# A vision tokenizer with spectral layers: groups of 16 values of the channel tile padded to 17

## The diff under test

Each group of 16 values in the two channel tiles that are loaded (`act_in`) and the two stored activations (`act_out`) becomes a group of 17, the last of which no instruction of the tokenizer's computation reads; so elements of a quarter lie 68 bytes apart instead of 64. The buffer in memory grows in the same way (each run of 512 values becomes 544), and the transfers carry the unread values along. `act_out` is set to zero once at the start, so that they are defined. The access patterns of four kinds of instructions follow: ScalarE's write of the activation (first and middle passes), VectorE's transpose to pixels that reads it, and the convolution's weight loads (middle and last passes). The last pass's own writes to `act_out`, in runs of 512, stay.

```diff
+STEP = 17
...
-        act_d = nc.dram_tensor("act_scratch", (pairs, 4, C, 4, CH), F32).ap()
+        act_d = nc.dram_tensor("act_scratch", (pairs, 4, C, 4, 32 * STEP), F32).ap()
...
-        act_in = [sb(f"act_in{p}", [128, PX]) for p in range(2)]
+        act_in = [sb(f"act_in{p}", [128, 128 * STEP]) for p in range(2)]
...
-        act_out = [sb(f"act_out{p}", [128, PX]) for p in range(2)]
+        act_out = [sb(f"act_out{p}", [128, 128 * STEP]) for p in range(2)]
...
                 # channels(), first pass and middle passes
-                e.activation(act_out[q][:, :].rearrange("p (q x j r) -> p j q r x", q=4, x=32, j=4)[:, k],
+                e.activation(act_out[q][:, :].rearrange("p (q x s) -> p q s x", q=4, x=32)[:, :, 4 * k:4 * k + 4],
...
                 # pixels(), first pass and middle passes
                 e.transpose(act_px[k % 2][:, :].rearrange("p (q r x) -> p q r x", q=4, r=4),
-                            act_out[q][:, :].rearrange("p (q x j r) -> p j q r x", q=4, x=32, j=4)[:, k]).then_inc(px_ready, 1)
+                            act_out[q][:, :].rearrange("p (q x s) -> p q s x", q=4, x=32)[:, :, 4 * k:4 * k + 4]).then_inc(px_ready, 1)
...
                 # conv(), middle passes and last pass
-                taps = act_in[p][:, :].rearrange("p (x j r) -> p j r x", j=4, r=4)[:, j]
+                taps = act_in[p][:, :].rearrange("p (x s) -> p s x", s=STEP)[:, 4 * j:4 * j + 4]
...
             # VectorE, at the start
+            for p in range(2):
+                e.memset(act_out[p][:, :], 0.0)
```

## The program it belongs to

```python
h = layer_norm(x @ fc0_w + fc0_b, ln0_g, ln0_b)
h = jnp.transpose(h, (0, 3, 1, 2))
for i in range(LAYERS):                       # 4 layers, 32 channels
    w1 = w1r[i] + 1j * w1i[i]
    w2 = w2r[i] + 1j * w2i[i]
    x1 = spectral_conv(h, w1, w2)             # rfft2, mix 2 x 12 x 12 modes, irfft2
    x2 = jnp.einsum('bchw,oc->bohw', h, conv_w[i]) + conv_b[i][None, :, None, None]
    h = x1 + x2
    h = jnp.transpose(h, (0, 2, 3, 1))
    h = layer_norm(h, ln_g[i], ln_b[i])
    if i < LAYERS - 1:
        h = gelu(h)
    h = jnp.transpose(h, (0, 3, 1, 2))
h = jnp.transpose(h, (0, 2, 3, 1))
h = gelu(h @ fc1_w + fc1_b)
h = gelu(h @ fc2_w + fc2_b)
h = h @ fc3_w + fc3_b
```

## Where the time went without the edit

| what | us |
|---|---|
| time before, median of 3 runs | 7909.56 (7902.47 to 7911.64) |
| profiled execution, its own time | 7903.82 |
| its span in the trace | 7902.0 |
| PE busy (matmuls) | 6964.5 (88%) |
| PEld busy (weight loads) | 4423.1 (56%) |
| DVE busy | 4964.6 (63%) |
| ACT busy | 4612.9 (58%) |
| POOL busy | 1965.8 (25%) |
| one iteration of a middle pass (same VectorE multiply at 3013.85 and at 3029.99) | 16.14 |
| one iteration of the first pass (same bit guess at 502.49 and at 517.64) | 15.15 |

### Its profile

The page is one execution under the profiler, slowest core; times in us unless marked ns, Lnnn a source line. Parts: engine busy times, 40 slices in busy tenths (PEclk is TensorE's granted clock), DMA queues, the critical chain, the costliest instruction groups (busy, mean ns, idle before and its releaser), DMA issues. The chain is left out here.

```text
span 7902.0 us, 143273 instructions
## 1 busy us (share of the span) xinstructions
PE 6964.5 (88%) x38740; PEld 4423.1 (56%) x38740; DVE 4964.6 (63%) x7825; ACT 4612.9 (58%) x7617; POOL 1965.8 (25%) x7764
## 2 busy tenths in 40 slices
PE   7777789999899999899999889999999948888888
PEld 2222366767667677667677644444444425555555
DVE  7888757777667777667777533333333357777775
ACT  5666556666556666556666456666666634444443
POOL 3444223333223333133333112222222200000000
PEclk8888899999999999999999999999999968888888
DMA  3444456666556666556666511111111143322330
GB/s 80 93 93 93 131 161 148 148 151 152 161 153 147 150 150 152 168 144 147 151 152 149 172 48 44 44 44 45 49 44 44 38 115 84 70 69 69 77 92 5
DMA packets 716425, 835.02 MB, mean 106 GB/s; under 512 B 473032, under 2 KB 514120, under 8 KB 683464
## 3 DMA queue, kind: packets, MB, share of 16 engines
q1 hardware_dynamic: 716360, 834.23, 41.8%
HBM read 477.44 MB, written 356.58 MB: 106 GB/s over the span
## 5 line engine op out<-in xcount | busy, mean ns | idle before, releaser
L537 PEld LDWEIGHTS H<-sb_conv_block,sb_act_in 128*128 128x128 f32 x6144 | 1384.7, 310 | 194.7 <-DVE sb_unit L697 111.9
L537 PE MATMUL H<-sb_conv_block,sb_act_in 128*128 128x128 f32 x6144 | 1477.6, 389 | 9.1 <-DVE sb_unit L697 7.1
L964 POOL TENSOR_TENSOR sb_root_gap<-sb_rstd_all 128x32 f32<-128x32 f32 x640 | 152.5, 238 | 3824.3 <-DVE sb_rstd_all L691 2000.4
L626 ACT ACTIVATE sb_act_out<-sb_ut,sb_shift_col,sb_gain_col 128x512 f32<-128x512 f32 x768 | 964.0, 1257 | 30.2 <-DVE sb_ut L704 16.6
L709 DVE STREAM_TRANSPOSE sb_act_px<-sb_act_out 128x512 f32<-128x512 f32 x768 | 790.7, 1030 | 204.9 <-PE TP L557 203.9
L697 DVE TENSOR_TENSOR sb_unit<-H,sb_rstd_all 128x512 f32<-128x512 f32 x768 | 520.2, 677 | 426.3 <-POOL sb_rstd_all L976 426.3
L685 DVE TENSOR_REDUCE sb_var_all<-sb_square 128x16 f32<-128x528 f32 x768 | 515.9, 693 | 235.1 <-ACT sb_square L618 235.1
L904 DVE TENSOR_REDUCE sb_var_all<-sb_square 128x16 f32<-128x528 f32 x256 | 168.1, 698 | 754.2 <-ACT sb_square L855 754.2
L765 PEld LDWEIGHTS H<-sb_conv_block,sb_act_in 128*128 128x128 f32 x2048 | 465.8, 309 | 206.9 <-issue 148.0
L788 PE MATMUL M<-sb_dense,sb_fc_w 128*64 128x512 f32 x2048 | 524.5, 611 | 51.7 <-ACT sb_dense L862 46.6
L862 ACT ACTIVATE sb_dense<-M,sb_fc_shifted 128x512 f32<-128x512 f32 x512 | 324.3, 684 | 399.2 <-PE H L780 399.2
(11 more groups left out here) (285 smaller groups left out, 13189.5 us busy)
## 6 DMA issues: line engine op xcount, KB each, us to landing
act_scratch<-sb_act_out SPq DMA_DIRECT2D x1024, 256.0 KB, 4.0
sb_act_in<-act_scratch SPq DMA_DIRECT2D x256, 1024.0 KB, 7.9
spectrum_in<-sb_f_sb SPq DMA_DIRECT2D x512, 78.0 KB, 2.4
sb_x_in<-spectrum_in SPq DMA_DIRECT2D x48, 832.0 KB, 4.3
spectrum_out<-sb_y_sb SPq DMA_DIRECT2D x48, 832.0 KB, 4.5
sb_z_in<-spectrum_out SPq DMA_DIRECT2D x512, 78.0 KB, 6.5
blk_rows_b<-scan_rows SPq DMA_DIRECT2D x128, 260.0 KB, 6.5
blk_rows_bb<-scan_rows SPq DMA_DIRECT2D x128, 260.0 KB, 7.4
```

Source lines behind the costliest of these rows:

```text
L537: e.matmul(rows[:, r], taps[:, r], conv_block[:, :], start=(r == 0), stop=False, skip_group_check=True)
L626: e.activation(act_out[q][:, :].rearrange("p (q x j r) -> p j q r x", q=4, x=32, j=4)[:, k], ut[k % 2][:, :].rearrange("p (q r x) -> p q r ...
```

## Measured

The kernel now needs 0.67% more time.

The kernel became slower: 7961.9 us median (7944.06 to 7976.92, four runs) against 7909.9 before, a ratio of 1.0067 with a 95% interval of 1.0045 to 1.0088. The fastest of the four ran at a mean granted TensorE clock of 0.940, as the profiled execution of the kernel before did in 7903.82 us, so some 40 us of the loss come without a lower clock; the others ran at 0.933 to 0.936. The profiled execution took 7976.92 us, its span is 7975.1 us.

What follows compares the result with a forecast made beforehand. TensorE was taken to be at its limit in the middle passes, with a VectorE and GpSimd ring close behind; gains of 250, 70 and 155 us less about 4 for memsets made 470, so 7440 us, range 7360 to 7570.

Steps and rivals of the forecast that it cites:

- the premise that 64 bytes are a dear distance and 68 a cheap one: Convolution weight loads: distance, not scatter, is dear; at 68 bytes about 130 ns from 225, TensorE gains about 3 us an iteration.
- The rival that was named: Strided access costs the same beyond some distance; nothing shortens, bytes and unaligned rows slow stores: about 7950 us; same 0.03, slower 0.02.
- a ring: Middle passes: VectorE reduces, seeds, waits for GpSimd's Newton steps and goes on; 16.14 us per iteration, 192 iterations; sets the end.
- 16.14 less 1.3: Middle-pass iteration: 0.68 us from two pixel transposes and 0.6 us from waits for squares, taken as 1.3 us.
- VectorE's waits for squares: Middle passes: waits fed by TensorE, 0.63 us and one of 0.21, of which 0.6 count, would go.
- the wait of 2.22 us for GpSimd: Middle passes: VectorE's wait for GpSimd, 2.22 us, would stay.
- the middle passes: Term of the sum: 1.3 us times 192 iterations, 250 us gained.
- the last pass: Convolutions hold up the dense layers; 32 loads an iteration give 3 us, of which 2.4 count: 155 us gained.
- the first pass: VectorE with ScalarE sets the time: about 1.1 us of 15 gained for 64 iterations, 70 us.
- The memsets and the transfers: Costs against the gain: two memsets of the stored tile, about 4 us; 6% more bytes in transfers that are loaded ahead.

## Review

### Why the prediction was wrong

**The main cause of the outcome.** The three accesses that the change spreads from 64 to 68 bytes (the convolution's weight loads, VectorE's transpose to pixels, ScalarE's write of the activation) cost at 68 bytes what they cost at 64, and a little more: the loads took 314 ns instead of 310, the transpose 1052 instead of 1030, the write 1267 instead of 1257. With accesses 68 bytes apart and the transfers of before, the kernel took 7965.3 us against 7902.3 (ratio 1.0079); with the padded transfers and accesses 64 bytes apart it took 7916.1 us (1.0014). So the loss is in the instructions. An iteration of a middle pass takes 16.26 us instead of 16.14 (medians), about 22 us for 192 of them, and the busy time of the weight loads rose by 21.8 us there. TensorE is the busiest engine of those passes (3158.94 of 3396 us), and VectorE waits for it in front of its transposes as long as before (208 and 204 us in all), which points to the loads; no run lengthened one of the three accesses alone, so their shares are argued, not shown.

**The step that failed** is the premise that 64 bytes are a dear distance and 68 a cheap one: the prediction put a load at 68 bytes at about 130 ns of busy time, from 225, and it was 229. The premise rested on one comparison: weight loads of the mixing stage that read values 52 bytes apart took 198 ns in the mean, those of the convolution, 64 bytes apart, 310 ns. Both are loads of 128x128 float32 values, but of two kinds. The mixing loads belong to transposes, for which the trace has one load each (624 for 12 rows, 4 layers and 13 columns); a float32 product has two (6144 for 192 iterations of 16 products). The dense base of each kind stood in the profile before: 142 ns for the transposes of the gathered rows in the middle passes (116 partitions, 128 columns), 197 ns for the mixing products. Against 142, the 198 ns at 52 bytes were the dear price, not the cheap one. A run with these transposes reading at 32 bytes showed 201 ns, and with the mixing products reading at 16 bytes 327 ns instead of 197, in the very stage whose loads had seemed cheap. In the convolution itself, 16, 32, 52 and 60 bytes gave 327, 333, 353 and 326 ns: no distance from 16 bytes up is cheap.

**The rival that was named came true in its first half.** The prediction gave as its other way that scattered accesses beyond some distance cost the same whatever the residue, so that nothing shortens, and that the added bytes and the rows no longer aligned to 64 bytes slow the stores, to about 7950 us. Nothing shortened, and the measured time is 7962 us. But the bytes and the stores are not what cost: with them alone the kernel took 14 us more. That the number was met so closely is in part luck. All that was not faster had got 5% of the chances, far too little for a premise that hung on one row, with the base rows of both kinds within reach.

**The rest of the sum fits another change.** A variant of the kernel before whose three accesses are dense took 7441 us, where 7440 were forecast; its loads took 196 ns, VectorE's transpose 688 and ScalarE's write 808. The forecast had a ring set the end in the middle passes: VectorE reduces, makes its bit guess, waits for GpSimd's Newton steps (twelve operations, not the eleven of the text on the kernel before) and goes on. That held: an iteration took 14.92 us where 16.14 less 1.3 were forecast. Not all of its waits moved as forecast. Of VectorE's waits for squares, which were to go, one of 0.77 us stayed, and behind it a new wait of 1.26 us for GpSimd appeared; the wait of 2.22 us for GpSimd stayed, as forecast. The agreement to 1 us is luck: the middle passes gave 223 us where 250 were counted, the last pass 213 where 155 were counted, the first pass 23 where 70 were counted. In the last pass the busy time of the loads fell by 215 us (465.8 to 250.9) and all of it counted, where the forecast counted 2.4 of 3 us in an iteration. In the first pass the granted clock fell from 0.83 to 0.75; with the accesses 8 bytes apart and the clock at 0.81 it gave 63 us, close to the 70.

**The memsets and the transfers** were counted at about 4 us and nothing. The two memsets take 1.87 us each, and TensorE's first product starts 2.2 us later. With the padding and the old accesses the kernel took 14 us more (0.05 to 0.23%), and its profiled execution shows 4 us of added time in the passes of the tokenizer and 18 in the untouched block, so no cost of the longer transfers is seen in the passes.

**What stays open.** In the first pass, which has no convolution, the change cost 12 us at a granted clock of 0.81 instead of 0.83, with accesses alone as well as with the whole change; the transposes and writes account for at most 5 of them (2.4 us each in busy time), and why the clock was lower is not shown. The 20 us that the profiled run shows in the untouched block go with its granted clock there (0.83, 0.84, 0.85 and 0.86 for 1600, 1598, 1590 and 1580 us with the change, with bytes alone, with accesses alone and before); no run shows whether the padding lowers that clock.

### What to carry to other kernels

Before a pad is added against a dear stride, find out what the stride costs at other distances, within the same instruction: here four distances in one kernel, a line for each, settled it in one run. Take a price from a row of the same kind, with the same number of instructions for each operation and at the same granted clock, and compare with its dense twin; the same shape is not enough. What shortens an access is to have its values next to each other, or 8 bytes apart: with the values next to each other the kernel took 7441 us against 7902, with a pad of one value in 16 it gained nothing. The 461 us are the price of the scatter and not yet a gain: in that kernel the values land in wrong places, and what it costs to bring them into a dense layout was not measured.

### What the runs showed of the hardware

The price of a scattered access depends little on how far it reaches, and not in the order of the distances. Float32 weight loads of 128x128 took 196 ns dense and 197 ns at 8 bytes, then 327 at 16, 333 at 32, 353 at 52, 326 at 60, 310 at 64 and 314 at 68; VectorE's transpose of 128x512 took 688 dense and at 8 bytes, then 1130, 1087, 1088, 1056, 1030 and 1052; ScalarE's write 808 dense, 853 at 8 bytes, then 1319, 1318, 1284, 1267, 1257 and 1267. The full price begins between 8 and 16 bytes for all three. The Trainium skill (SBUF - State Buffer, Door 1) has lines of 16 bytes and full bandwidth from two hits in a line: the step agrees with that, for loads and the transpose to within 1 ns; ScalarE's write already pays 45 ns at 8 bytes. Beyond it, 64 bytes is the cheapest of the scattered distances on all three engines, and 52 bytes the dearest for the weight loads, in the middle passes (353 ns) as in the last (352, beside 326, 332 and 323 at 16, 32 and 60 bytes). The distances from 16 to 60 bytes come from one execution.

A scattered load of the convolution takes the same at either level of the granted clock, a dense one does not. In the middle passes of the kernel before, at 64 bytes, it took 310 ns in the mean at 2.4 GHz and 308 at 1.2 GHz (6078 and 66 loads); dense, the same load took 191 and 331 ns (5927 and 217 loads). So at the lower clock a dense load is as dear as a scattered one.
